# Four blocks of 128 tokens through a front and a back program, merged by a table of turns

### What is the reference?

```python
def reference(x, ...):                        # x: per token 75 nodes x 3 channels
    for i in (0, 1, 2):                       # token stage: 3 -> 128 -> 128 -> 64 channels
        x = einsum('uv,btvo->btuo', A, x @ W[i]) + b[i]
        x = (x - m[i]) * g[i] * rsqrt(v[i] + EPS) + be[i]
        if i < 2: x = relu(x)
    h = x.mean(axis=2)                        # over the nodes
    h = layernorm(h + attention(h))           # one head, sequences of 64 tokens
    # lattice: 64 experts of 64 x 64, the best 6 per token, softmax of their logits
    h = layernorm(h + layernorm2(h + (sum_k score_k * (h @ lattice[idx_k])) @ out_w.T + out_b))
    # 16 query heads, one key/value head, rotary, rms norm, causal
    h = layernorm(h + rotary_attention(h))
    xn = layernorm(h) * gamma + beta          # 8 experts, the best 2 per token
    w_full = softmax_of_top2(xn @ Wr + br)
    for e in range(8):
        y += (gelu(xn @ W1[e] + b1[e]) @ W2[e] + b2[e]) * w_full[..., e, None]
    return layernorm(h + y)
```

### Which lines change?

Everything behind the token stage goes in four blocks of 128 tokens. Each block has a front program (first attention, gate, lattice) and a back program (rotary attention, experts). Fronts run one after the other; backs run on two sides, g (blocks 0 and 2) and h (blocks 1 and 3), each with its own banks and tiles. Each engine merges its four programs (t, f, g, h) by a table of turns: one letter is one step up to the next `yield`. To free banks, layer 1 of the token stage has one bank for both halves. The lattice goes in steps of four expert pairs, 128 columns each, for steps of two pairs of 256 columns. The expert weights are applied to the outputs of the second matmul, and the offsets b2 are added by one matmul. The filler matmuls are gone.

```diff
-CHUNKS = 2
-CT = TOKENS // CHUNKS
+CHUNKS = BLOCKS
...
+PE_TURNS = """
+t83 f t f t2 f t f t2 f t f t4 f t2 f t6 f t f t f2 t f2 t f2 t f2 t f2 t f2 t f2 t f t f t7 f t f t2 f t f t2
+f t f t4 f t2 f t6 f t2 f t2 f2 t f2 t f2 t f2 t f2 t f2 t f2 t f t f t6 f t f t f t f t2 f t f t4 f t2 f t6 f2
+t2 f2 t f4 t f2 g f2 h f g2 f2 h g f h f g2 f h g3 h2 g2 h2 g h f h g f h g f h f g f h f h g h f g f g h g h2
+f h f g f6 g f2 g f2 g f2 h f g5 h g2 f h g f h f h8 g f g2 h g h2 g2 h g h g h g h3 g2 h2 g h g h g h2 g h g
+h2 g3 h g h g2 h3 g h2 g h g h g h g h g h g h g h g h g h
+"""
...
+        def take_turns(turns, programs):
+
+            for turn in turns.split():
+                for _ in range(int(turn[1:] or 1)):
+                    next(programs[turn[0]], None)
+            for program in programs.values():
+                for _ in program:
+                    pass
...
-        y_ps, h0_ps, ah_ps, z_ps, mix_ps = bank[0], bank[1:3], bank[3:5], bank[5:7], bank[7]
...
+        y_ps, h0_ps, ah_ps, z_ps, abar_ps, mix_ps = bank[0], bank[1:3], bank[3:5], bank[5], bank[6], bank[7]
+        front_ps = bank[7], [(bank[6],)] * BLOCKS
+        back_ps = [(bank[0], (bank[2],), bank[5]), (bank[1], (bank[3],), bank[4]),
+                   (bank[0], (bank[2],), bank[5]), (bank[1], (bank[3], bank[6], bank[7]), bank[4])]
...
+                def layer1(u, pair):
+
+                    width = 2 * unit_positions(u) * V
+                    out, high, low = z_ps[:, 0:width], ah_h[:, pair, 0:width], ah_l[:, pair, 0:width]
+                    if pair == 1:
+                        pe.wait_ge(prod_done, u + 1)
+                    elif u > 0:
+                        pe.wait_ge(z_rectified, u)
...
+                def spread(i):
+
+                    if i >= len(ring):
+                        pe.wait_ge(z_ready, c * FOURS + i + 1 - len(ring))
+                    for n in range(4):
+                        e = 2 * (4 * i + n)
+                        ins = mm(ring[i % len(ring)][:, n * P:(n + 1) * P], flat(pick[:, e % TERM:e % TERM + 2]),
+                                 wT_terms[:, e // TERM], start=(n == 0), stop=True, skip_group_check=True)
+                    ins.then_inc(spread_done, 1)
...
+                def queries(i):
+
+                    if i >= len(ring):
+                        pe.wait_ge(dve_steps[side], dve_at(c, f"roped{i - len(ring)}"))
+                    for s in range(2):
+                        for q in range(2):
+                            p = 2 * i + q
+                            out = ring[i % len(ring)][:, (2 * s + q) * P:(2 * s + q + 1) * P]
+                            mm(out, q_wh[:, s, p * P:(p + 1) * P], mT[side][:], start=(s + q == 0), stop=False, skip_group_check=True)
+                            ins = mm(out, q_wl[:, s, p * P:(p + 1) * P], mT[side][:], start=False, stop=True,
+                                     skip_group_check=True)
+                    ins.then_inc(pe_steps[side], 1)
...
+            take_turns(PE_TURNS, {"t": tokens(), "f": in_turn(front, range(BLOCKS)), "g": in_turn(back, (0, 2)), "h": in_turn(back, (1, 3))})
...
-            def weigh(c, e):
-                m = c * EXPERTS1 + e
-                dve.wait_ge(h1_ready, m + 1)
-                tt(hid[m % 4], hid[m % 4], mlp_ps[m % MLP_RING][:, CT:2 * CT], ALU.mult).then_inc(hs_ready, 1)
...
+                dve.wait_ge(pe_steps[side], pe_at(c, "sec"))
+                weighted = vw[side][:, 0]
+                order(tt(weighted.rearrange("p (e d) -> p e d", d=D), sums[:].rearrange("p (e d) -> p e d", d=D),
+                         w8[side][:].unsqueeze(2).to_broadcast([P, EXPERTS1, D]), ALU.mult))
+                order.wait()
+                order(vec.tensor_reduce(res[c][:], weighted.rearrange("p (e d) -> p d e", d=D), AX_X, ALU.add))
```

More of the change, by code:

```diff
@@ L11 @@
+import functools
 import math
@@ new lines, in build, with per_block, per_side @@
+        b2_round = sb("b2_round", [TERMS, EXPERTS1 * D], BF16)
+        b2_terms = sb("b2_terms", [TERMS, EXPERTS1 * D], BF16)
+        b2_mask = sb("b2_mask", [TERMS, 2])
+        ones_bf = sb("ones_bf", [TERMS, P], BF16)
+        e_base = sb("e_base", [P, 1])
+        def per_block(name, shape, dt=F32):
+            return [sb(f"{name}{c}", shape, dt) for c in range(BLOCKS)]
+        def per_side(name, shape, dt=F32):
+            return [sb(f"{name}_{side}", shape, dt) for side in "gh"]
+        res = per_block("res", [P, D])
@@ L344, in build @@
[L344 to L348, removed]
+        q_w = raw[:, 0:4, :].rearrange("p b n -> p (b n)").rearrange("p (s n) -> p s n", s=2)
+        e1_w = raw[:, 4:6, :].rearrange("p b n -> p (b n)")
+        x_rot = per_side("x_rot", [P, D])
+        x_moe = per_side("x_moe", [P, 2, D])
+        moe_T = per_side("moe_T", [P, P], F32R)
+        rl = per_side("rl", [P, EXPERTS1])
@@ L351, in build, with hidden_parts @@
+        front_ps = bank[7], [(bank[6],)] * BLOCKS
+        back_ps = [(bank[0], (bank[2],), bank[5]), (bank[1], (bank[3],), bank[4]),
+                   (bank[0], (bank[2],), bank[5]), (bank[1], (bank[3], bank[6], bank[7]), bank[4])]
+        fold_ps = bank[6]
+        def hidden_parts(c):
+            places = (*back_ps[c][1], back_ps[c][0])
+            each = EXPERTS1 // len(places)
+            return [(range(n * each, (n + 1) * each), ps) for n, ps in enumerate(places)]
         consts_in, weights_in, b2_in = sem("consts_in"), sem("weights_in"), sem("b2_in")
@@ L397, in build, with pe_marks @@
-        h1_done, h1_ready, hs_ready = sem("h1_done"), sem("h1_ready"), sem("hs_ready")
-        sec_done, y2_read, out_sem = sem("sec_done"), sem("y2_read"), sem("out_sem")
+        lat_done, latT_ready, proj_done, base_ready = sem("lat_done"), sem("latT_ready"), sem("proj_done"), sem("base_ready")
+        pe_steps, act_steps, dve_steps, pool_steps = ([sem(f"{eng}_steps_{side}") for side in "gh"] for eng in ("pe", "act", "dve", "pool"))
+        def pe_marks(c):
+            return ("mT", "k", "q0", "q1", "q2", "kT", "q3", "norms", "vw0", "scores0", "vw1", "scores1", "pT0", "pT1", "o", "moe_T",
+                    "r", *(f"hidden{m}" for m in range(len(hidden_parts(c)))), "sec")
@@ L442, in w0_half, with in_turn @@
             return slice(half * HALF * CH, (half + 1) * HALF * CH)
+        def in_turn(program, blocks):
+            for c in blocks:
+                yield from program(c)
+        def take_turns(turns, programs):
[5 more added lines that the diff above has]
+                    pass
         def wait_if(eng, name, count):
@@ L479, in _ @@
+            sp.wait_ge(out_sem, BLOCKS * 16)
         @block.gpsimd
         def _(pool):
-            order = Chain(pool, pool_order)
+            orders = {stream: Chain(pool, pool_order[stream]) for stream in "tfgh"}
             tt = pool.tensor_tensor
-            order(pool.memset(gate_wT[D:P], 0.0))
-            order.wait()
-            order(pool.memset(half_neg[:], -0.5))
-            pool.memset(ones[:], 1.0).then_inc(ones_set, 1)
-            pool.memset(x_rep[:], 0.0).then_inc(x_zeroed, 1)
@@ L1222, in y_highs, with tokens, hidden, mixed @@
-            def y_highs(g):
-                act.wait_ge(y_done, g + 1)
-                for q in range(2):
-                    at = y_halves[q]
-                    go(y_grid(g)[at, :, q], y_rows[at], ACT.Identity, bias=cols[at, COL_ONES:COL_ONES + 1]).then_inc(y_high, 1)
-            def copy_hT(c):
+            orders = {stream: Chain(act, act_order[stream]) for stream in "tfgh"}
+            def tokens():
+                order = orders["t"]
+                def hidden(u, part):
+                    if u < TOK_UNITS and part < len(unit_rows(u)):
+                        rows_n = unit_rows(u)[part]
+                        act.wait_ge(l0_done, parts_through(u - 1) + part + 1)
+                        go(h0_sb[0:rows_n, u % 2, part, :], h0_ps[part][0:rows_n, :], ACT.Relu).then_inc(h0_ready, 1)
+                def mixed(u, pair):
+                    act.wait_ge(amix_done, u * 2 + pair + 1)
+                    if u > 0:
+                        act.wait_ge(z_done, u * 2 - 1 + pair)
+                    width = 2 * unit_positions(u) * V
+                    go(ah_h[:, pair, 0:width], ah_ps[pair][:, 0:width], ACT.Copy).then_inc(ah_high, 1)
+                def rectify(u):
+                    act.wait_ge(z_done, u * 2 + 2)
+                    if u > 1:
+                        act.wait_ge(s_ready, u - 1)
+                    width = 2 * unit_positions(u) * V
+                    go(prod[:, u % 2, 1, 0:width], z_ps[:, 0:width], ACT.Relu, bias=bn_bias[:, 1:2]).then_inc(z_rectified, 1)
+                def y_highs(g):
+                    act.wait_ge(y_done, g + 1)
+                    for q in range(2):
+                        at = y_halves[q]
+                        go(y_grid(g)[at, :, q], y_rows[at], ACT.Identity, bias=cols[at, COL_ONES:COL_ONES + 1]).then_inc(y_high, 1)
+                act.wait_ge(ones_set, 1)
```

(219 more changed lines are left out.)

2095 lines of the change are left out of this document (832 added, 1263 removed).

### What did one profiled run look like?

How to read it: one execution, slowest core, us unless ns; L and a number is a source line. 1 busy time by engine, 2 the same in 40 slices (tenths; PEclk the granted TensorE clock), 3 DMA queues, 4 the chain that set the end, 5 groups by cost and what they waited for, 6 DMA issues and landing times.

```text
span 350.8 us, 6039 instructions; the slowest of 8 cores (336.1 to 350.8 us)
## 1 busy us (share of the span) xinstructions
PE 314.1 (90%) x2200; PEld 250.1 (71%) x2204; DVE 227.4 (65%) x546; ACT 179.8 (51%) x397; POOL 143.8 (41%) x214
## 2 busy tenths in 40 slices
PE   2799999999999999999996999699879889767994
PEld 2699898989798988999885954233567666556773
DVE  3546667877878795758577556785564687546542
ACT  3366767676666768676772511200242769613321
POOL 3025576765657573646552410030271462422011
PEclk9999999999999999999997869956985999978555
DMA  7960000000000000000000000000000000000000
GB/s 154 290 205 2 2 2 1 2 0 2 0 3 0 1 2 0 2 0 3 1 2 1 0 2 0 2 0 0 2 1 3 0 2 2 0 2 1 2 7 7
DMA packets 4180, 6.19 MB, mean 18 GB/s; under 512 B 1687, under 2 KB 2925, under 8 KB 3896
## 3 DMA queue, kind: packets, MB, share of 16 engines
q1 hardware_dynamic: 4152, 5.83, 6.1%
HBM read 5.69 MB, written 0.13 MB: 17 GB/s over the span
## 4 chain that ended last, share of the span: by engine, by line
PE 63%; DVE 16%; ACT 9%; issue 5%; POOL 3%; DMA 1%; SPq 1%; POOLq 0%; DVEq 0%; ACTq 0%
PE bank L729 10%; PE bank L731 9%; PE bank L905 5%; PE bank L745 5%; PE bank L716 4%; PE bank L742 3%; PE bank L897 3%; PE bank L743 3%; PE bank L1168 3%; ACT ah_h L1212 3%; ACT h_sb L1205 2%; PE bank L707 2%; DVE y_hl L1475 2%; DVE ah_l L1482 2%; PE bank L1143 2%
## 5 line engine op out<-in xcount | busy, mean ns | idle before, releaser
L1482 DVE TENSOR_TENSOR ah_l<-bank,ah_h 128x450 fp32r<-128x450 f32 (+1 forms) x88 | 53.6, 609 | 51.6 <-ACT ah_h L1212 50.9
L525 POOL TENSOR_TENSOR prod<-prod,abar 128x450 f32<-128x450 f32 (+1 forms) x44 | 45.9, 1042 | 86.4 <-ACT prod L1220 86.3
L1212 ACT ACTIVATE ah_h<-bank 128x450 fp32r<-128x450 f32 (+1 forms) x88 | 47.0, 534 | 53.7 <-PE bank L731 53.3
L729 PE MATMUL bank<-mix,h_sb 128*128 128x150 f32 x336 | 73.9, 302 | 0.0
L731 PE MATMUL bank<-mix,h_sb 97*128 97x150 f32 x336 | 72.2, 296 | 0.0
L729 PEld LDWEIGHTS bank<-mix,h_sb 128*128 128x128 f32 x336 | 57.9, 194 | 5.9 <-ACT h_sb L1205 1.4
L731 PEld LDWEIGHTS bank<-mix,h_sb 97*128 97x128 f32 x336 | 55.0, 195 | 0.0
L1205 ACT ACTIVATE h_sb<-bank 128x512 f32<-128x512 f32 (+1 forms) x86 | 49.7, 594 | 3.6 <-PE bank L716 1.4
L533 POOL TENSOR_TENSOR prod<-prod 128x444 f32<-128x444 f32 x41 | 40.2, 980 | 6.2 <-POOL prod L525 0.5
L716 PE MATMUL bank<-w_hl,y_hl 128*128 128x512 f32 (+1 forms) x86 | 39.3, 461 | 2.3 <-DVE y_hl L1475 2.3
L745 PE MATMUL bank<-ah_l,w_h 128*128 128x450 f32 (+1 forms) x88 | 34.4, 391 | 4.7 <-DVE ah_l L1482 4.2
(11 more groups left out here) (263 smaller groups left out, 529.7 us busy)
## 6 DMA issues: line engine op xcount, KB each, us to landing
lat_w<-in_lat_w_dram SPq DMA_DIRECT2D x1, 1024.0 KB, 6.1
vw<-in_q_w_dram SPq DMA_DIRECT2D x1, 1024.0 KB, 7.7
rows<-in_rows_dram SPq DMA_DIRECT2D x1, 516.0 KB, 5.7
pT<-in_w_blocks_dram SPq DMA_DIRECT2D x2, 256.0 KB, 4.1
vw<-in_e_w_dram SPq DMA_DIRECT2D x1, 512.0 KB, 7.0
x_t<-in_x_dram SPq DMA_DIRECT2D x1, 281.2 KB, 5.3
p_sc<-in_mask_dram SPq DMA_DIRECT2D x1, 256.0 KB, 7.0
e_w<-in_e_w_dram SPq DMA_DIRECT2D x1, 256.0 KB, 6.7
```

The lines of the kernel that those rows point to most:

```text
L525: ins = tt(nodes, nodes, abar[:].unsqueeze(1).to_broadcast([CH, width // V, V]), ALU.mult)
L729: mm(ah_ps[pair][:, at:at + 2 * V], h0_sb[:, u % 2, 0, chans], mix[:, 0], start=(q == 0), stop=False, skip_group_check=True)
L1212: go(ah_h[:, pair, 0:width], ah_ps[pair][:, 0:width], ACT.Copy).then_inc(ah_high, 1)
L1482: tt(ah_l[:, pair, 0:width], ah_ps[pair][:, 0:width], ah_h[:, pair, 0:width].bitcast(F32), ALU.subtract).then_inc(ah_ready, 1)
```

### How long did it take before?

| | |
|---|---|
| time, median of 3 runs | 353.25 us (348.69 to 355.44) |
| span of the profiled execution, slowest core | 350.8 us, its own time is the span of core 0 |
| spans of the 8 cores | 336.1 to 350.8 us |
| mean granted TensorE clock, core 0 | 0.900 |
| PE busy | 314.1 us (90%), 2200 matmuls |
| DVE busy | 227.4 us (65%) |
| ACT busy | 179.8 us (51%) |
| POOL busy | 143.8 us (41%) |

### What did the forecast say?

TensorE was taken to bound the kernel, with both its work and idle gaps counting after 175 us. 353 + 4 (net work) - 10 (clock) - 13 (filled gaps) = 334 us, range 318 to 352.

### Faster or slower?

Change in run time: +10.6%.

| | before | after |
|---|---|---|
| time, median | 353.25 us (348.69 to 355.44) | 386.2 us (386.2 to 389.87) |
| ratio to before, 95% interval | | 1.1056 [1.0674, 1.1438] |
| the same program again, beside new runs of before | 353.21 us | 387.93 us, 1.1025 [1.0951, 1.11] |
| span of the profiled execution, slowest core | 350.8 us | 384.4 us |
| mean granted clock of that core | 0.900 | 0.820 |

The profiled execution of the changed kernel counts as a slow one, since the median core of one die took 383.8 us and that of the other 377.9 us, but a fast execution took the same 386.2 us.

The account below looks back on a forecast made before the run.

Parts of the forecast that it names:

- More matmuls for less filler, net 4 us: TensorE work: 16 us removed (fillers, expert-weight spreading, split offsets) against matmuls added by blocks of 128; net +4 us.
- The hidden layer was put at 2 us: Experts' hidden layer in blocks of 128: 64 matmuls for 32, about 2 us more TensorE work.
- The lattice and its spreads, put 7 us higher: Lattice and its spreads, because of narrower matmuls: 5 and 2 us more TensorE work.
- The fillers, put at 8.9 us: Filler matmuls removed from TensorE: 8.9 us of the 16 us taken away.
- Fronts move under the token stage at full clock: Two thirds of front steps before TensorE's last token step; some 35 us of lattice work near 1.00, worth 6 us.
- The feared way to the slower side: Fixed order stalls the token stream, layer 1's single bank shortens slack: 18 us over 44 units; 358 us, no faster.
- The denser tail gets a better clock, 10 us in all with the moved work: After 300 us, denser TensorE work gains 4 us by the clock, beside 6 us from lattice work moved earlier.
- Two streams fill each other's gaps, 13 us: Two back programs on own banks fill each other's waits; TensorE idle after 175 us falls from 27 to 14 us.
- the two backs of a side, put at 100 us in series: Tail: one back is a chain of near 50 us, two in series per side near 100 us.

### Why was the prediction wrong?

The main cause: in the changed kernel TensorE runs the last 168 us at a mean granted clock of 0.59, where the kernel before had 0.79 in its last 165 us. Split in slices of 2 us, the span grew by 33.6 us, and 30.5 us of it are TensorE busy at a reduced clock (62.1 for 31.6 us); the work counted at full clock grew by 2.5 us and the idle time by 0.6 us.

- The forecast was 334 us, as 353 + 4 of work, 10 less by the clock, 13 less by filled gaps. The time was 386.2 us.
- More matmuls for less filler, net 4 us: 2.5 us measured, but by luck, as the prices behind it were wrong both ways. I took busy time over count, 0.23 to 0.32 us, for one query matmul. From start to start it is 0.12 us at full and 0.21 us at half clock, in streams of 128 columns as of 256, so the cut doubles what queries and hidden layer cost. The hidden layer was put at 2 us, where the same prices as for the queries give 5.4. The lattice and its spreads, put 7 us higher, show no cost: at half clock 4 lattice records of 256 columns took 1.06 us, and so did 8 of 128. Cutting the matmuls of the kernel before, nothing else, gave 363.9 us and 10.7 us more work, and 96 more query and hidden matmuls at 0.11 to 0.12 us are 11 us of work by themselves. The fillers, put at 8.9 us, were 5.9 us of work when they alone were left out.
- Fronts move under the token stage at full clock: held. The first 216 us ran at 1.00 with 204.8 us busy and 11.2 us idle, where the kernel before had 10.3 us idle in its first 186 us; the single bank of layer 1 and the fixed turns did not stall it. The feared way to the slower side was not the one that came.
- The denser tail gets a better clock, 10 us in all with the moved work: this step failed, by 40 us, and it is the one that turned the outcome: the clock loss rose by 30.5 us where it was to fall by 10. I took a TensorE that is busy by the records for one that keeps its clock. After the gap at 216 to 220 us the clock went to 0.50 and stayed there for 48 us, with no slice of 4 us under 3.5 us busy. Up to 253 us the two sides and the last front offer nothing over 150 columns there; 512-column matmuls of the values stand at 253.7, 261.8 and 264.4 us, and from 270 us the clock was back. With the same number and order of matmuls, but 256 columns streamed by most of the queries and the hidden layer, the kernel took 367.3 us and its clock loss fell from 62 to 30.5 us. So in this order the narrow streams are what kept the clock down. The Trainium skill's "TensorE: Matmul & The Clock Gate", Part 1, says that "the default state is throttled, and activity releases the throttle". The fall of the clock behind the gaps at 216 to 220 us agrees with that; the 48 us at 0.50 with TensorE's row full do not, where the row is taken for activity, and there the measurement decides. The section "Back-to-back issue gap" of the same page has the spacing of matmuls set by the weight load and the matmul together; the equal step of 128 and 256 columns here agrees.
- Was it the loss of the fillers? No: the kernel before without them took 352.6 us, ratio 0.9972 [0.991, 1.0035].
- Was it the order of turns and its chains? With 96 narrow matmuls of 0.21 us left out (the low weight halves of queries and hidden layer, some 20 us) the kernel got 19.6 us faster, so TensorE set the pace and not a chain elsewhere. And in one execution of the unchanged program a core that had the full clock from 236 to 260 us ended 17 us ahead of one that had half (12 us of it in these 24 us).
- Two streams fill each other's gaps, 13 us: failed as well. Idle time was 37.3 for 36.7 us. Near 350, 362 and 378 us both sides stand in the same kind of stretch (exponentials, norms, the end), and nothing is left to put in between. The gap near 314 us is made by the order of turns: TensorE waits 3.96 us for VectorE's first step of block 2 on side g, whose input ScalarE had written at 313.4 us, while VectorE ends block 1 and the last front before it takes that step at 316.7 us. And the two backs of a side, put at 100 us in series, took from 232 to 384 us.

What stays open: in the order of before the cut matmuls lost only 4 us to the clock, so width alone does not doom it. Nor does it save it: on the slowest core of the kernel before, lattice matmuls of 256 columns filled TensorE at 0.50 from 230 to 242 us, while with the 256-column matmuls of spreads, lattice, queries and hidden layer cut to 128 the slowest core had 1.00 from 234 to 244 us in the same stage. My guess is that the order decides, as it gives the narrow stream its length; that is not shown, for the order was not varied. And even with the wide streams the changed kernel stays 1.04 times the one before, with 10 us more work and 6 us more idle time: the overlap pays nothing back here.

### What carries over to other kernels?

Price a matmul by its step from start to start, and check whether that step changes with the columns: where it does not, a smaller tile pays the old price for less. Before a stage is cut into narrow tiles, price its stream at half clock too, as it may stay there; busy time at a granted clock of 0.50 is no sign of health. Streaming the same tokens twice is a cheap way to test whether the width of a stream is what holds the clock down. Split a span into work at full clock, clock loss and idle before blaming an order or a wait.

### What did the hardware show that I had not expected?

- TensorE stood at 1.2 GHz for 48 us while its records were full; two other cores of the chip, in the same execution, were at 2.4 GHz from 236 to 260 us, half of that stretch.
- A matmul of 128 and one of 256 columns with a 128-column weight load, both in the reduced float32 form, follow each other, in streams of one width, in the same 0.21 us at half and 0.12 us at full clock; lattice matmuls, with 64 columns of weights, cost half as much with half the columns.
- Redundant columns in the queries and the hidden layer cost 7.7 us of work and 5.6 us of idle time and gave 31.6 us of clock loss back; 24 separate matmuls of 512 columns cost 29.5 us of work for 37.3 us.
